# Row statistics a stage ahead, and VectorE work moved between places in the state-space rows

### What is the reference?

```python
x = x + attention(layernorm(x))
x = x + mixture(layernorm(x))
x = x + state_space(layernorm(x))
x = x + mixture(layernorm(x))
# layernorm(x) = (x - mean(x)) / sqrt(var(x) + 1e-5), over the 256 values of a token
# mixture: probs = softmax(x @ Wg); one of 8 experts a token, 256 places each;
#          out = gate * (silu(x @ W1) * (x @ W3)) @ W2 + shared expert of the same form
# state_space, of a sequence of 512 tokens:
h = rmsnorm(x, ln1_w);  z, xBC, dt = split(h @ W_in)
xBC = silu(sum(xp[:, k:k + l] * conv_w[k] for k in range(4)) + conv_b)   # 512 channels
xv, B, C = split(xBC);  dt = softplus(dt + dt_bias);  y = ssd(xv * dt, dt * a, B, C, chunk=128) + D * xv
h = x + rmsnorm(y * silu(z), norm_w) @ W_out
out = h + (silu(rmsnorm(h, ln2_w) @ w1) * (rmsnorm(h, ln2_w) @ w3)) @ w2
```

### What was edited?

A new object, `NextNorm`, holds mean, variance and power for a mixture. Twelve of the 16 tiles (rows 0 to 2) are now measured in the stage in front of it: in the last attention batch at steps 10, 12, 13 (four tiles each) and 14 (the arithmetic on them), and during the feed-forward steps of the last state-space row. The mixture itself measures the last four tiles only. Its throwaway transposes go from 40 to 22.

In the state-space rows `convolution(b + 1, 1)` goes from row b + 1 to the end of row b; the places c1, c2, c3 of the feed-forward steps stand one convolution differently; the two scalings of rows (`xh`, `hx`) go behind the feed-forward steps of chunks 1 and 2; the scaled values `xd` and `t0` get two buffers and are made for chunk c + 1 ahead of the wait for the output of chunk c.

```diff
+class NextNorm:
+    def row(self, dve, X, t):
+        dve.bn_stats(self.stats[:, t, :], X[:, t, :]).then_inc(self.done, 1)
+    def finish(self, dve):
...
+        dve.wait_ge(done, n)
+        dve.tensor_tensor(tot, s[:, :, 1], s[:, :, 4], ALU.add).then_inc(done, 1)
...
+        dve.tensor_tensor(self.ve[:, 0:n], q, m2e, ALU.add).then_inc(done, 1)
+    def power(self, pool, nhalf):
+        pool.wait_ge(self.done, self.n + 7)
+        pool.tensor_tensor(self.rstd[:, 0:self.n], self.ve[:, 0:self.n], nhalf, ALU.pow).then_inc(self.ready, 1)
# attention, VectorE
+                    if b == B - 1 and s in (10, 12, 13):
+                        if s == 10:
+                            misc.wait_emptied(dve, m_emptied, f"wo{b - 1}_1")
+                        for t in range(TB):
+                            after.row(dve, X, TB * (10, 12, 13).index(s) + t)
+                    if b == B - 1 and s == 14:
+                        after.finish(dve)
# mixture, VectorE
                 def normalize(b):
...
-                    dve.wait_ge(rstd_ready, 1 if b == 0 else 2)
+                    if b == B - 1:
+                        dve.wait_ge(rstd_ready, 1)
...
-                statistics(0)
-                variances(0)
-                statistics(1)
                 normalize(0)
-                statistics(2)
+                normalize(1)
...
                 turned(0)
-                statistics(3)
-                variances(1)
+                normalize(2)
                 hidden(dve, 0, 0)
-                normalize(1)
+                last_statistics()
                 hidden(dve, 0, 1)
                 turned(1)
-                normalize(2)
# mixture, TensorE
-                throwaway(40)
+                throwaway(22)
# state space, ScalarE
                         act.activation(xc[:, f, :], ca[:, f % 2, :], ACT.Silu, bias=conv_b[:, f:f + 1]).then_inc(conv_out, 1)
-                        if f > 0:
-                            fill(f"c{f}")
+                        if f > 1:
+                            fill(f"c{f - 1}")
+                    fill("c3")
# state space, VectorE
+                def values(b, c):
+                    if c < TB - 1:
+                        for h in range(2):
+                            dve.tensor_scalar(xd[:, c % 2, h, :], xtm[:, c, :], dec[:, c, h:h + 1], None, ALU.mult)
+                    for h in range(2):
+                        ins = dve.tensor_scalar(t0[:, c % 2, h, :], xtm[:, c, :], heads[:, 2, h:h + 1], None, ALU.mult)
+                    ins.then_inc(xd_done, 1)
...
-                    for f in range(1, NF):
+                    if first:
+                        convolution(0, 1)
+                        proj.factors(dve, 1)
+                        dve.wait_ge(proj.stat, 24)
+                    for f in range(2, NF):
                         convolution(b, f)
...
-                        fill(f"c{f}")
-                    dve.wait_ge(cur_ready, b + 1)
-                    for t in range(TB):
-                        ins = dve.tensor_scalar(xh[:, t:t + 1, :], X[:, bass.ds(TB * b + t, 1), :], cur[:, 0, t:t + 1],
-                                                cur[:, 1, t:t + 1], ALU.subtract, ALU.mult)
-                    ins.then_inc(xh_ready, 1)
+                        fill(f"c{f - 1}")
+                    fill("c3")
...
-                    if not last:
-                        dve.wait_ge(xh_ready, b + 1)
-                        current(b + 1)
-                        front_scale(b + 1, hx)
                     fill("tm")
+                    values(b, 0)
...
                         fill(c)
+                        if c < TB - 1:
+                            values(b, c + 1)
+                        if c == 1:
+                            skipped_rows(b)
+                        if c == 2 and not last:
+                            dve.wait_ge(xh_ready, b + 1)
+                            current(b + 1)
+                            front_scale(b + 1, hx)
                         dve.wait_ge(y_done, AHEAD + q + 1)
...
                     if not last:
                         step_decay(b + 1)
+                        convolution(b + 1, 1)
                     low(b, 1, ft_l, ft_h)
...
+                def next_norm(p):
...
+                    if 1 <= p <= TILES - TB:
+                        after.row(dve, X, p - 1)
+                    if p == TILES - TB + 2:
+                        after.finish(dve)
```

More of the change, by code:

```diff
@@ L143, in run, with __init__, begin @@
         dve.tensor_tensor(self.ve[:, :], q, m2e, ALU.add).then_inc(done, 1)
+class NextNorm:
+    def __init__(self, m):
+        self.mean, self.ve, self.rstd = (m.sb(f"next_{n}", [P, TILES]) for n in ("mean", "ve", "rstd"))
+    def begin(self, m):
+        self.n = TILES - TB
+        self.stats, self.tmp = m.sb("next_stats", [P, self.n, 6]), m.sb("next_tmp", [P, 5, self.n])
+        self.done, self.ready = m.sem("next_done"), m.sem("next_ready")
+    def row(self, dve, X, t):
+        dve.bn_stats(self.stats[:, t, :], X[:, t, :]).then_inc(self.done, 1)
+    def finish(self, dve):
+        n, s, done = self.n, self.stats, self.done
+        tot, dif, m2, q, m2e = (self.tmp[:, i, :] for i in range(5))
+        dve.wait_ge(done, n)
+        dve.tensor_tensor(tot, s[:, :, 1], s[:, :, 4], ALU.add).then_inc(done, 1)
+        dve.tensor_tensor(dif, s[:, :, 1], s[:, :, 4], ALU.subtract).then_inc(done, 1)
+        dve.tensor_tensor(m2, s[:, :, 2], s[:, :, 5], ALU.add).then_inc(done, 1)
+        dve.wait_ge(done, n + 3)
+        dve.tensor_scalar(self.mean[:, 0:n], tot, 0.5, None, ALU.mult).then_inc(done, 1)
+        dve.scalar_tensor_tensor(q, dif, 0.25, dif, ALU.mult, ALU.mult).then_inc(done, 1)
+        dve.tensor_scalar(m2e, m2, 1.0 / D, EPS, ALU.mult, ALU.add).then_inc(done, 1)
+        dve.wait_ge(done, n + 6)
+        dve.tensor_tensor(self.ve[:, 0:n], q, m2e, ALU.add).then_inc(done, 1)
+    def power(self, pool, nhalf):
+        pool.wait_ge(self.done, self.n + 7)
+        pool.tensor_tensor(self.rstd[:, 0:self.n], self.ve[:, 0:self.n], nhalf, ALU.pow).then_inc(self.ready, 1)
 class Slots:
@@ L178, in attention_stage @@
 def attention_stage(nc, x_dram, wqkv, wo, rope, X, ident, banks, xd, ys, zero_rows, zeroed, const_loaded, const_loads,
-                    expert_weights, projections, norms_dram, split_experts, split_proj, staging, first_loaded):
+                    expert_weights, projections, norms_dram, split_experts, split_proj, staging, first_loaded, after):
     with ExitStack() as ctx:
@@ L193, in attention_stage @@
         rstd = sb("rstd", [P, TB])
-        nhalf = sb("nhalf", [P, TB])
+        nhalf = sb("nhalf", [P, TILES - TB])
+        after.begin(m)
         xn = sb("xn", [P, TB, D])
@@ L412, in power @@
                         pool.wait_ge(xn_ready, TB * r)
-                    pool.tensor_tensor(rstd[:, :], ln.ve[:, :], nhalf[:, :], ALU.pow).then_inc(rstd_ready, 1)
+                    pool.tensor_tensor(rstd[:, :], ln.ve[:, :], nhalf[:, 0:TB], ALU.pow).then_inc(rstd_ready, 1)
                 def rotation_sums(r, t):
@@ L482, in _ @@
                         split(j)
+                after.power(pool, nhalf[:, :])
             @block.scalar
@@ L1065, in experts_stage @@
 def experts_stage(nc, stage, split_experts, wg, X, ident, consts, token_ids, stack, xd, y, banks, zeroed, zeroings, NE,
-                  ahead=None, held=(), out=None, stored=None):
+                  after, ahead=None, held=(), out=None, stored=None):
     upper, ones, rank, first_slot = consts
@@ L1081, in experts_stage @@
         stats = sb("stats", [P, TILES, 6])
-        tot, dif, m2, mean, sq, m2e, ve, rstd, nhalf = (
-            sb(n, [P, TILES]) for n in ("tot", "dif", "m2", "mean", "sq", "m2e", "ve", "rstd", "nhalf"))
+        tot, dif, m2, sq, m2e, nhalf = (sb(n, [P, TILES]) for n in ("tot", "dif", "m2", "sq", "m2e", "nhalf"))
+        mean, ve, rstd = after.mean, after.ve, after.rstd
         xn = [sb(f"xn{b}", [P, TB, DW]) for b in range(B)]
@@ L1121, in experts_stage @@
         combined = sem("combined")
-        LN_AT = (TB, TILES + 7)
+        LAST_ROW = slice(TILES - TB, TILES)
         ROUTE_A, ROUTE_B = 8, 13
@@ L1253, in _ @@
                     ahead.set_up(pool)
-                for part, (lo, hi) in enumerate(((0, TB), (TB, TILES))):
-                    pool.wait_ge(stat, LN_AT[part] + 7)
-                    pool.tensor_tensor(rstd[:, lo:hi], ve[:, lo:hi], nhalf[:, lo:hi], ALU.pow).then_inc(rstd_ready, 1)
+                pool.wait_ge(stat, TB + 7)
+                pool.tensor_tensor(rstd[:, LAST_ROW], ve[:, LAST_ROW], nhalf[:, LAST_ROW], ALU.pow).then_inc(rstd_ready, 1)
                 pool.wait_ge(zeroed, 16 * zeroings)
@@ L1380, in step, with last_statistics @@
                         dve.wait_ge(route, steps[0])
-                def statistics(b):
-                    for t in range(TB * b, TB * (b + 1)):
+                def last_statistics():
+                    at = LAST_ROW
```

(74 more changed lines are left out.)

### What does the profiler show before the change?

The page is one execution under the profiler, slowest core; times in us unless marked ns, Lnnn a source line. Parts: engine busy times, 40 slices in busy tenths (PEclk is TensorE's granted clock), DMA queues, the critical chain, the costliest instruction groups (busy, mean ns, idle before and its releaser), DMA issues. The chain is left out here.

```text
span 1004.2 us, 17568 instructions
## 1 busy us (share of the span) xinstructions
PE 864.8 (86%) x6580; PEld 702.9 (70%) x6580; DVE 627.8 (63%) x1540; ACT 444.6 (44%) x971; POOL 243.0 (24%) x319
## 2 busy tenths in 40 slices
PE   6678988988999789999675978978978798899995
PEld 5444444444544579999564968978978698799994
DVE  4778967866884455354598576675665544554455
ACT  2446766766777344243242442542442232443331
POOL 3014714832982023232110000100100000233220
PEclk9799999999999999999877899999999799999998
DMA  9700820850684261392260000000000002923815
GB/s 270 238 1 12 298 94 21 302 211 1 251 302 198 98 257 48 120 333 96 78 267 0 2 1 1 2 0 0 0 1 1 1 2 74 417 86 122 295 43 179
DMA packets 46493, 118.49 MB, mean 118 GB/s; under 512 B 5892, under 2 KB 28572, under 8 KB 42064
## 3 DMA queue, kind: packets, MB, share of 16 engines
q1 hardware_dynamic: 43344, 109.44, 30.3%
q0 software_dynamic: 3072, 8.03, 2.2%
HBM read 69.96 MB, written 47.87 MB: 117 GB/s over the span
## 5 line engine op out<-in xcount | busy, mean ns | idle before, releaser
L683 DVE TENSOR_REDUCE attn_nm<-banks 128x2 f32<-128x1024 f32 x128 | 154.1, 1218 | 34.1 <-PE banks L875 33.6
L539 ACT ACTIVATE attn_pt<-banks 128x512 f32<-128x512 f32 x256 | 139.6, 597 | 30.6 <-PE banks L897 27.6
L897 PE MATMUL banks<-attn_qp,attn_kp 64*128 64x512 f32 x256 | 103.4, 470 | 6.2 <-ACT attn_pt L539 5.4
L875 PE MATMUL banks<-attn_kp,attn_qp 64*128 64x512 f32 x256 | 89.6, 468 | 9.7 <-DVE attn_nm L683 6.8
L1192 ACT ACTIVATE moe_sil<-banks 128x256 f32<-128x256 f32 (+1 forms) x96 | 36.6, 382 | 135.7 <-PE banks L67 135.0
L65 PE MATMUL banks<-ssm_ft_hi,ssm_w_hi 128*128 128x256 f32 x256 | 77.2, 301 | 17.9 <-DVE ssm_work L1884 17.6
L912 PE MATMUL banks<-attn_pt,attn_v 128*32 128x256 f32 x1024 | 82.4, 397 | 6.8 <-ACT attn_ot L528 6.8
L1202 DVE TENSOR_TENSOR moe_hid<-moe_sil,banks 128x256 f32<-128x256 f32 (+1 forms) x96 | 40.1, 419 | 65.2 <-ACT moe_sil L1192 64.5
L1973 POOL TENSOR_TENSOR ssm_rq<-ssm_ms,proj_nhalf 128x4 f32<-128x4 f32 x8 | 11.7, 1460 | 268.7 <-DVE ssm_ms L2254 268.7
L897 PEld LDWEIGHTS banks<-attn_qp,attn_kp 64*128 64x128 f32 x256 | 42.7, 187 | 47.1 <-ACT attn_pt L539 25.2
L66 PE MATMUL banks<-ssm_ft_lo,ssm_w_hi 128*128 128x256 f32 x256 | 73.4, 287 | 0.0
(11 more groups left out here) (334 smaller groups left out, 2567.2 us busy)
## 6 DMA issues: line engine op xcount, KB each, us to landing
moe_expert_hi<-split_experts SPq DMA_DIRECT2D x14, 704.0 KB, 6.7
moe_expert_lo<-split_experts SPq DMA_DIRECT2D x14, 704.0 KB, 8.0
attn_raw<-in_wexp SPq DMA_DIRECT2D x18, 544.0 KB, 4.8
split_experts<-split_first_hi SPq DMA_DIRECT2D x5, 1088.0 KB, 6.5
split_experts<-split_first_lo SPq DMA_DIRECT2D x5, 1088.0 KB, 8.6
moe_expert_hi<-split_experts SPq DMA_DIRECT2D x14, 384.0 KB, 8.2
moe_expert_lo<-split_experts SPq DMA_DIRECT2D x14, 384.0 KB, 9.7
split_experts<-split_second_hi SPq DMA_DIRECT2D x4, 1088.0 KB, 6.6
```

The source lines that it names most:

```text
L539: act.activation(pt[:, T % 3, a, :], ps_sc[:, a % 2, :], ACT.Exp, scale=HD ** -0.5).then_inc(exp_done, 1)
L683: dve.tensor_reduce(nm[:, qt, 2 * i:2 * i + 2], ps_ring[:, ring.slot(name), :, :], AX_X, ALU.max, negate=True).then_inc(emptied["dve"], 1)
L875: ins = pe.matmul(o[:, half, :], qp[rows, i, at:at + P], kp[rows, i // 2, :], start=True, stop=True)
L897: pe.matmul(ps_sc[:, a % 2, :], kp[rows, g, P * kt:P * (kt + 1)], qp[rows, 2 * g + a // 2, :], start=True, stop=True).then_inc(sc_filled, 1)
```

### How fast was the old version?

| | |
|---|---|
| median of 3 runs | 1003.57 us (1003.29 to 1009.33) |
| the profiled execution: time, span | 1006.05 us, 1004.2 us |
| attention, first mixture, state space, second mixture (from the timeline) | 0 to 343, to about 480, to 846, to the end |
| TensorE busy | 864.8 us (86%) |
| VectorE busy | 627.8 us (63%) |
| ScalarE busy | 444.6 us (44%) |
| GpSimd busy | 243.0 us (24%) |
| VectorE, tenths busy in 40 slices of 25.1 us | 4778967866884455354598576675665544554455 |
| TensorE, tenths busy in the same slices | 6678988988999789999675978978978798899995 |
| granted TensorE clock, tenths of full speed | 9799999999999999999877899999999799999998 |

### What was expected?

The prediction took TensorE's waits for VectorE in the filled state-space rows as the main bound. Filled rows 13.5, row 0 2 and first mixture 3.5, less 1 for attention, summed to 18 us gained: 985.5 us, range 976 to 995.

### Faster or slower?

New time over old: 0.991, so faster.

The changed kernel took 993.7 us (median of 6 runs, 990.87 to 997.21), the kernel before 1003.67 us beside it: a ratio of 0.991, 95% interval 0.9888 to 0.9933. That is 0.9% faster, where 985.5 us, 1.8% faster, was forecast: the time lies inside the forecast's range of 976 to 995 us, but the gain is half of what was forecast. The profiled execution took 990.87 us, so its span of 989.1 us is that of one of the fastest runs, while the profile of the kernel before is of a run slower than its median (1006.05 us): between the two profiles lie 15.2 us, between the medians 10.0.

The account below looks back on a forecast made before the run.

Parts of the forecast that it names:

- TensorE is the engine to feed in the three filled rows: State-space rows 1 to 3: TensorE waits about 9 us a row for VectorE; half, 4.5 us a row, 13.5 us, is gained.
- The convolution, the scaled rows and the scaled values can all leave the busy stretch: Filled state-space rows: one convolution (some 2.8 us), two scalings (1.4 us each) and scaled values (0.8 us a chunk) fit, tightly, in pauses.
- The new pause of 2.81 us: VectorE's pause ahead of the low part of the feed-forward input, 2.81 us, named as a real pause to receive moved work.
- The granted clock stays as it is: TensorE's clock over the kernel: the prediction does not mention it, and its sum has no term for it.
- Row 0, unfilled, gains 2 us: First state-space row, the unfilled one: about 2 us gained.
- The first mixture gains 3.5 us: Start of the first mixture: ready statistics and 22 throwaway transposes bring the first turn about 2.5 us earlier; 3.5 us together.
- The statistics cost the last attention batch 1 us: Last attention batch: twelve statistics and their finish, about 5.5 us of VectorE, which is 40% busy there; 1 us charged.
- The second mixture gains nothing: Start of the second mixture: no gain, since its first product waited for the shared weights until 857.18.

### Why the forecast missed by half

The main cause of the measured 0.9%, where 1.8% was forecast, is that one part of the change, the state-space rows' second convolution moved to the end of the row in front, made the kernel slower. The same kernel with that convolution back in its place took 985.6 us, against 995.4 us for the changed kernel on the same chip, and the old kernel with this move alone took 1014.4 us against 1003.0 us. All that was gained came from the rest: the statistics alone brought 4.8 us (998.2 against 1003.0 us), and the scaled rows and values are left with some 11 of the 16 us that the kernel without the moved convolution gained over the old one (985.6 against 1001.7 us). That share is a difference; they were never run alone.

Point by point:

- *TensorE is the engine to feed in the three filled rows, waits some 9 us a row for VectorE's gated products and scaled values, and half of that can be had, 4.5 us a row.* The wait was about right: 25.0 us in three rows. In the changed kernel 15.9 us of it were left, and the rows gave 1.1, 3.9 and 2.0 us. With the statistics ahead and the scaled rows and values moved, but the convolution in place, 11.9 us were left and the rows were 4.4, 5.8 and 4.9 us shorter (in the fastest of four runs). So the sum of 4.5 us a row, which counted on the convolution too, was met without it.
- *The convolution, the scaled rows and the scaled values can all leave the busy stretch, since they fit in real pauses.* This is the step that failed, and for the convolution only. The forecast looked at its new place, and not at what its leaving does to the order behind it. The third convolution uses the sum buffer of the first. Before, the second convolution filled the time until ScalarE had read that buffer, behind a table load and two other activations. Without it VectorE stood 4.13 us at the buffer, and TensorE's third feed-forward step, which had run at once, waited 3.09 us for the work behind (the fourth waited 1.43 us instead of 2.56). The old kernel with this move alone had the same 4.13 us. The Trainium skill, ScalarE: Activation LUTs, section "What ACT_TABLE_LOAD costs", gives 1283 ns for a table load; the trace agrees, with 1.28 us. With four buffers instead of two the kernel took 984.9 us. That is 10.5 us less than the changed kernel, and within the spread of the runs as much as with the convolution put back (985.6 us): even where the wait is gone, no gain from moving it is seen.
- *The new pause of 2.81 us holds a convolution of 2.8 us.* It did at the ends of rows 1 and 2, where TensorE had no pause of 0.6 us or more for the low part behind it. At the end of row 0 the pause of the kernel before was only 0.70 us (the line below); there the low part was late, and TensorE waited 1.32 us for it.

```profile
571.90 1.29 DVE L2091 TENSOR_TENSOR ssm_ft_lo<-banks,ssm_ft_hi 128x512 fp32r<-128x512 f32 x2 [0.70 <-ACT ssm_ft_hi L1991]
```

- *The granted clock stays as it is.* That was taken for granted in the sum and was wrong. The changed kernel spent 140 us of a run at 1.2 GHz, the kernel before 115 us; among the runs of either kernel, each microsecond more at 1.2 GHz went with 0.3 us more of time, so about 7 to 9 us were given back (an estimate). Filling the 3.09 us pause with 24 throwaway transposes, with no wait for VectorE taken away, took 22 us of the time at 1.2 GHz away and made the kernel 4.4 us faster. The Trainium skill, TensorE: Matmul & The Clock Gate, Part 1, says that the array's clock is halved after the engine has been idle, and that the number of matmuls which run slow at a kernel's start varies between runs of the same kernel. The traces agree with the first: behind the pause of 3.09 us a product took 0.41 us instead of 0.28. Of the second they show the like in the middle of a kernel: one row of the same kernel had 6 us of low clock in one profile and 14 us in another. The same page of the Trainium skill puts the penalty (in its section "Terms") at half of the time spent at the low clock; here 0.27 to 0.33 was measured, and the estimate goes by that.
- *Row 0, unfilled, gains 2 us.* It gained nothing (71.08 and 71.20 us), because the second convolution of row 1 is now done in it; with that put back it took 69.71 us, 1.4 us less than before.
- *The first mixture gains 3.5 us.* Undersized: in the trace it gave 6.5 us from its start to the first low part of the state-space stage, since the first turn came 2.6 us earlier and the second turn 4.2 us. Over whole runs the statistics and the fewer throwaway transposes brought 4.8 us (0.4 to 6.2 us by the interval), attention included; the two were not run apart.
- *The statistics cost the last attention batch 1 us, where VectorE is 40% busy.* With them in place and a like clock the stage lasted 343.16 us, against 343.19 us without: nothing. The 40% holds for the stage's last 43 us (41%), not for its last 88 (62%).
- *The second mixture gains nothing, as it waits for the shared weights.* Right. It looked 3.0 us shorter in the first comparison (158.4 and 155.4 us), but with its old order it also took 155.4 us in another run: the shared weights landed 8.6 us after the stage's start there, and 11.4 us in the profile before.

How the loss of some 10 us divides between longer waits and the lower clock is an estimate, not shown: by the time at 1.2 GHz some 3 and 7 us, by the profiles 4 to 5 us of idle TensorE and 5 to 9 us of slower products. No run kept the waits and fixed the clock throughout.

### What carries over to other kernels?

Before work is moved out of a busy stretch, ask what stood behind it and which buffer that needs: an operation may be what covers the wait for a buffer. Look at every place that is to receive the work, not at one of them: here the pause was 2.8 us at two of three row ends and 0.70 us at the third. Lay the granted clock of each stretch beside its length. Where a change has several parts, leave each one out once; a gain overall says nothing of every part.

### What did the runs show that was not expected?

- The time of one and the same kernel spread over 8 to 11 us (990.8 to 998.9, and 996.2 to 1007.2 us), and went with the time at 1.2 GHz with a correlation of 0.83 and 0.94.
- With a like sum of waiting in row 1 (4.98 us in pieces of 0.46, 3.09 and 1.43; 4.54 us in pieces of 1.30, 2.54 and 0.70) one profile spent 14 us of the row at 1.2 GHz, the other 3 us. Why was not settled; a row with the same pauses also differed by 8 us between two profiles of one kernel.
- A low clock also came without more idle time of TensorE: the attention stage lasted 343.2 us in one profile and 348.0 us in another of kernels whose attention code is the same, at mean clocks of 0.96 and 0.93, with 48.2 and 45.5 us of idle TensorE.
